# Cross-attention in 32 batch passes: keys in chunks of 128, head pairs split between the two halves of the rows, maxima of four heads in one group of 64x64 matmuls

**Trace summary.** How to read it: one execution, slowest core, us unless ns; L and a number is a source line. 1 busy time by engine, 2 the same in 40 slices (tenths; PEclk the granted TensorE clock), 3 DMA queues, 4 the chain that set the end, 5 groups by cost and what they waited for, 6 DMA issues and landing times. The chain is left out here.

```text
span 1217.8 us, 29266 instructions
## 1 busy us (share of the span) xinstructions
PE 1070.9 (88%) x12104; PEld 741.0 (61%) x12104; DVE 770.5 (63%) x1412; ACT 622.3 (51%) x877; POOL 315.1 (26%) x312
## 2 busy tenths in 40 slices
PE   3259999999999999499965899999999999938998
PEld 2136777777777777245542677777777777824554
DVE  5748777777777774534466777777777777543443
ACT  3025666666666655134441666666666665613443
POOL 5344322433224300300032433234332331010000
PEclk7678999999999999599986999999999999966999
DMA  9966866466654520122157744443444422011221
GB/s 229 198 144 154 177 154 126 116 144 154 156 126 117 138 74 3 36 72 93 62 117 194 194 125 132 131 126 103 128 133 127 125 78 78 3 36 40 89 73 39
DMA packets 111392, 138.23 MB, mean 114 GB/s; under 512 B 16049, under 2 KB 98378, under 8 KB 110812
## 3 DMA queue, kind: packets, MB, share of 16 engines
q1 hardware_dynamic: 109614, 135.77, 43.9%
q0 software_dynamic: 624, 0.17, 0.2%
q10 hardware_dynamic: 1022, 0.40, 0.2%
HBM read 55.86 MB, written 0.67 MB: 46 GB/s over the span
## 5 line engine op out<-in xcount | busy, mean ns | idle before, releaser
L524 DVE TENSOR_REDUCE mx<-bank 112x1 f32<-112x500 f32 x768 | 502.6, 677 | 220.0 <-PE bank L336 218.7
L509 ACT ACTIVATE e_sb<-wide 125x896 f32<-125x896 f32 x384 | 352.2, 918 | 258.4 <-PE wide L372 258.4
L336 PE MATMUL bank<-shared,q_all 102*112 102x500 bf16 x768 | 296.4, 393 | 54.0 <-DMA q_all<-e_sb 20.5
L372 PE MATMUL wide<-q_all,shared 102*125 102x112 bf16 x3072 | 256.9, 227 | 0.7 <-DVE q_all L548 0.7
L769 POOL TENSOR_TENSOR k_f<-k_f,k_hi 128x500 f32<-128x500 f32 x96 | 112.9, 1176 | 473.2 <-ACT k_f L485 473.2
L372 PEld LDWEIGHTS wide<-q_all,shared 102*125 102x125 bf16 x3072 | 208.7, 138 | 30.1 <-DVE q_all L548 1.0
L391 PE MATMUL bank<-e_sb,v_sb 125*32 125x168 f32 x3072 | 190.4, 319 | 6.5 <-issue 6.0
L1079 DVE TENSOR_TENSOR shared<-shared 128x448 f32<-128x448 f32 x128 | 79.5, 625 | 122.5 <-PE wide L1049 105.2
L336 PEld LDWEIGHTS bank<-shared,q_all 102*112 102x112 bf16 x768 | 100.9, 132 | 89.8 <-issue 38.4
L1067 ACT ACTIVATE shared<-bank,b_sb 128x448 f32<-128x448 f32 x128 | 80.5, 634 | 112.7 <-PE bank L1038 103.1
L391 PEld LDWEIGHTS bank<-e_sb,v_sb 125*32 125x32 f32 x3072 | 61.1, 108 | 119.9 <-issue 97.6
(11 more groups left out here) (134 smaller groups left out, 609.1 us busy)
## 6 DMA issues: line engine op xcount, KB each, us to landing
shared<-k_hi SPq DMA_DIRECT2D x288, 125.0 KB, 3.1
shared<-k_mid SPq DMA_DIRECT2D x192, 125.0 KB, 3.1
ctx_sb<-in_ctx_t SPq DMA_DIRECT2D x30, 750.0 KB, 4.8
shared<-k_lo SPq DMA_DIRECT2D x96, 125.0 KB, 3.8
shared<-in_fw SPq DMA_DIRECT2D x32, 256.0 KB, 2.6
shared<-gate_scratch SPq DMA_DIRECT2D x16, 448.0 KB, 3.5
mask_sb<-in_mask SPq DMA_DIRECT2D x54, 109.4 KB
shared<-in_mask SPq DMA_DIRECT2D x4, 1312.5 KB, 25.5
```

The source lines that it names most:

```text
L336: i = nc.tensor.matmul(bank[k % 2][0:TR, 0:TK], q_all[0:rows, p, 2 * S * b:2 * S * b + 2 * S], k_stack[0:rows, b % NK, p, cols], start=Tru ...
L372: i = nc.tensor.matmul(wide[c % 2][0:CK, half, TR * n:TR * n + TR], k_stack[0:rows, b % NK, p, CK * c:CK * c + CK], q_all[0:rows, p, 2 * S ...
L509: nc.scalar.activation(e_sb[0:CK, c % 3, :].rearrange("p (h n) -> p h n", h=2), wide[c % 2][0:CK, :, 0:4 * TR], ACT.Exp, scale=scale_e)\
L524: nc.vector.tensor_reduce(out=mx[:, b % 2, n // PAIRS, n % PAIRS:n % PAIRS + 1], in_=bank[k % 2][0:TR, 0:TK], axis=AX, op=ALU.max).then_in ...
```

**Timings so far.**

| | before |
|---|---|
| time, median of 3 | 1225.84 us (1220.05 to 1231.8) |
| the profiled execution's own time | 1220.41 us |
| its span in the profile | 1217.8 us |
| TensorE matmul busy | 1070.9 us (88%) |
| TensorE weight loads busy | 741.0 us (61%) |
| VectorE busy | 770.5 us (63%) |
| ScalarE busy | 622.3 us (51%) |
| VectorE maxima (L524), 768 | 502.6 us, 677 ns each |
| granted TensorE clock, 80 to 450 us and 660 to 1060 us | 0.98 and 0.99 |
| share of the DMA engines busy in the same stretches | 0.59 and 0.43 |

**Task.**

```
def _L0_xattn_ref(input_Q, input_K, input_V, mask, Wq, bq, Wk, bk, Wv, bv):
    Q = _split_heads(input_Q @ Wq.T + bq)
    K = _split_heads(input_K @ Wk.T + bk)
    V = _split_heads(input_V @ Wv.T + bv)
    scores = -jnp.einsum('bhqd,bhkd->bhqk', Q, K) / np.sqrt(DIM_HEAD)
    scores = scores + mask[:, None, :, :]
    attn = jax.nn.softmax(scores, axis=-1)
    ctx = jnp.einsum('bhqk,bhkd->bhqd', attn, V)
    return ctx.transpose(0, 2, 1, 3).reshape(b, -1, NUM_HEADS * DIM_HEAD)
...
x = x + jnp.tanh(g_xattn[0]) * _L0_xattn_ref(_layernorm(x), ctx_1024, ctx_1024, mask_BxSxS2_ff0, ...)
x = x + jnp.tanh(g_ffn[0]) * _L0_ffn_ref(_layernorm(x), ...)
x = x + jnp.tanh(g_xattn[1]) * _L1_xattn_ref(_layernorm(x), ctx_1024, ..., mask_SxS2_fk0)
x = x + jnp.tanh(g_ffn[1]) * _L1_ffn_ref(_layernorm(x), ...)
```

**Change tried.** Keys go in 11 chunks of 128 and one of 92. Each head of a pair has 64 rows of its own (0 to 63, 64 to 127): 8 groups of 8 rows with six part rows, one shift slot and one mask slot; three of the slots of each kind carry the three parts, the others hold ones on the key side and zeros on the query side. The maxima are made 12 times a batch instead of 24 times: four matmuls of 64 rows, 56 queries and 500 keys, for two pairs of heads, each in its quarter of the array, into two banks of PSUM; VectorE reduces both banks in one instruction of 120 x 2 x 500. The maxima of the batch after next begin at chunk 7 instead of chunk 10. The shift rows are transposed once, copied by ScalarE and brought into the stacked queries by two transfers from ScalarE's queue. The mask rows of a batch take two transfers instead of one, and the ones on the query side are copied in after the mask comparison.

```diff
-CH, CK = 12, 125
+CH, CK = 12, 128
...
+GROUP = 8
+SIDE = GROUP * A
+SHIFT_SLOT, MASK_SLOT = TERMS, TERMS + 1
 NK, NX = 3, 3
-RING_START, RING_STEPS = 29, 25
+STEPS, AHEAD, ROWS_AT = 12, 5, 9
...
+def slot(first, side, i0=0, i1=3):
+    start = SIDE * side + GROUP * i0 + first
+    return slice(start, SIDE * side + GROUP * (i1 - 1) + first + 1, GROUP)
+
+
+def keys(c):
+    return min(CK, S2 - CK * c)
...
-        bank = [es.enter_context(nc.psum_tensor(f"bank{i}", [P, 512], F32)) for i in range(4)]
+        ring = es.enter_context(nc.psum_tensor("ring", [P, 2, 512], F32))
+        bank = [ring[:, 0, :], ring[:, 1, :]] + [es.enter_context(nc.psum_tensor(f"bank{i}", [P, 512], F32))[:, :]
+                                                 for i in (2, 3)]
...
             def max_at(b, n):
-
-                if b == 0:
-                    return n
-                if n < 4:
-                    return 25 + n if b == 1 else RING_START + RING_STEPS * (b - 2) + (20 + n if n < 2 else 21 + n)
-                return RING_START + RING_STEPS * (b - 1) + n - 4
-
-            def turn_at(b):
-
-                if b == 0:
-                    return 24
-                return RING_START + RING_STEPS * (b - 1) + (22 if b < B - 1 else 20)
-
-            RING_ALL = turn_at(B - 1) + 1
+                return STEPS * b + n
+
+            RING_ALL = STEPS * B
 
             def max_steps(b, c):
 
-                if c < 10:
-                    return [(b + 1, 4 + 2 * c + i) for i in range(2) if b + 1 < B]
-                return [(b + 2, 2 * (c - 10) + i) for i in range(2) if b + 2 < B]
+                if b == 0 and c < AHEAD:
+                    return [(1, 2 * c), (1, 2 * c + 1)]
+                b1, n = divmod(STEPS * (b + 1) + AHEAD + c, STEPS)
+                return [(b1, n)] if b1 < B else []
...
+            def ring_at(k):
+                return wide[0] if k < STEPS and k % 2 else ring
+
             def max_scores(pe, b, n, masked):
 
-                th, p, k = n // PAIRS, n % PAIRS, max_at(b, n)
+                th, i, k = n // 4, n % 4, max_at(b, n)
                 if n == 0:
-                    pe.wait_ge(s[f"mask_rows_in{b % NK}"], 16 * (b // NK) + 16 if L == 0 else 16)
+                    pe.wait_ge(s[f"mask_rows_in{b % NK}"], 32 * (b // NK) + 32 if L == 0 else 32)
                     if b < NK:
-                        pe.wait_ge(s[f"ones_in{b}"], 16)
-                if p == 0:
+                        pe.wait_ge(s[f"ones_in{b}"], 48)
+                if i == 0:
                     pe.wait_ge(s[f"stacked{th}"], 16 * TERMS * (b + 1))
                 if b == QB and n == 0:
                     pe.wait_ge(s["q_far_stacked"], 16 * TERMS)
-                if k >= 2:
+                    pe.wait_ge(s["q_ones_far"], 96)
+                if k >= STEPS:
+                    pe.wait_ge(s["ring_done"], k)
+                elif k >= 2:
                     pe.wait_ge(s["ring_done"], k - 1)
                 cols = slice(TK * th, TK * th + TK)
-                rows = MASK_ROW if masked else ROWS
-                i = nc.tensor.matmul(bank[k % 2][0:TR, 0:TK], q_all[0:rows, p, 2 * S * b:2 * S * b + 2 * S],
-                                     k_stack[0:rows, b % NK, p, cols], start=True, stop=not masked)
+                dst = ring_at(k)
+                if masked and i == 0:
+                    wait_mask(pe, b, th)
+                for pp in range(2):
+                    for h in range(2):
+                        side, q0 = slice(SIDE * h, SIDE * h + SIDE), S * (2 * b + h)
+                        m = nc.tensor.matmul(dst[64 * pp:64 * pp + S, h, 0:TK], q_all[side, 2 * i + pp, q0:q0 + S],
+                                             k_stack[side, b % NK, 2 * i + pp, cols], start=True, stop=not masked,
+                                             skip_group_check=masked)
                 if masked:
-                    if p == 0 or n == 4:
-                        wait_mask(pe, b, th)
-                    i = nc.tensor.matmul(bank[k % 2][0:TR, 0:TK],
-                                         ident_q[:, 0:2, :].rearrange("k h q -> k (h q)"),
-                                         mask_sb[:, b % 2, cols], start=False, stop=True)
-                i.then_inc(s["ring_filled"], 1)
-
-            def shift_rows(k):
-                return bank[k % 2][SHIFT_ROW:SHIFT_ROW + 3, 0:4 * TR].bitcast(BF16)
-
-            def max_rows(pe, b):
-
-                k = turn_at(b)
+                    for h in range(2):
+                        m = nc.tensor.matmul(dst[0:64 + S, h, 0:TK],
+                                             ident_m[:, :, :].rearrange("k c q -> k (c q)")[:, 0:64 + S],
+                                             mask_sb[:, b % 2, cols], start=False, stop=True, skip_group_check=True)
+                m.then_inc(s["ring_filled"], 1)
...
+            def turn_shift(pe, b, c):
+
                 pe.wait_ge(s["shift_lo_ready"], b + 1)
-                pe.wait_ge(s["ring_done"], k - 1)
-                for p in range(PAIRS):
-                    i = nc.tensor.transpose(shift_rows(k)[:, TR * p:TR * p + TR], m_part[:, p, :], ident_b[0:TR, 0:TR])
-                i.then_inc(s["ring_filled"], 1)
+                return nc.tensor.transpose(shift_turned(c), m_part[0:64 + S, :, :, :].rearrange("q h t i -> q (h t i)"),
+                                           ident_b[0:64 + S, 0:64 + S])
...
                 if c == 0:
-                    pe.wait_ge(s["ring_done"], turn_at(b) + 1)
+                    pe.wait_ge(s["shift_in"], 32 * (b + 1))
                 if CH * b + c >= 2:
                     pe.wait_ge(s["exp_ready"], CH * b + c - 1)
                 elif c == 1:
                     pe.wait_ge(s["k_f_ready"], 9)
-                if masked and c % 4 == 0:
-                    wait_mask(pe, b, c // 4)
-                rows = MASK_ROW if masked else ROWS
+                if c == ROWS_AT + 2 and b + 1 < B:
+                    pe.wait_ge(s["shift_copied"], b + 2)
+                if masked and c in (0, 3, 7):
+                    wait_mask(pe, b, (c + 1) // 4)
                 for half in range(2):
                     for n in range(4):
                         p = 4 * half + n
                         i = nc.tensor.matmul(
-                            wide[c % 2][0:CK, half, TR * n:TR * n + TR],
-                            k_stack[0:rows, b % NK, p, CK * c:CK * c + CK], q_all[0:rows, p, 2 * S * b:2 * S * b + 2 * S],
+                            wide[c % 2][0:keys(c), half, TR * n:TR * n + TR],
+                            k_stack[:, b % NK, p, CK * c:CK * c + keys(c)],
+                            q_all[:, p, 2 * S * b:2 * S * b + 2 * S],
                             start=(n == 0), stop=(n == 3 and not masked), skip_group_check=True)
                     if masked:
-                        i = nc.tensor.matmul(wide[c % 2][0:CK, half, 0:4 * TR],
-                                             mask_sb[:, b % 2, CK * c:CK * c + CK],
+                        i = nc.tensor.matmul(wide[c % 2][0:keys(c), half, 0:4 * TR],
+                                             mask_sb[:, b % 2, CK * c:CK * c + keys(c)],
                                              ident_q[:, :, :].rearrange("k h q -> k (h q)"),
                                              start=False, stop=True, skip_group_check=True)
+                if c == ROWS_AT and b + 1 < B:
+                    i = turn_shift(pe, b + 1, c)
...
                 for c in range(CH):
                     steps = max_steps(b, c)
                     scores(pe, b, c, masked)
-                    if c == CH - 1 and b + 1 < B:
-                        max_rows(pe, b + 1)
-                    if steps:
-                        max_scores(pe, *steps[0], masked)
                     project_ahead(pe, b, c)
-                    if steps:
-                        max_scores(pe, *steps[1], masked)
+                    for step in steps[:-1]:
+                        max_scores(pe, *step, masked)
                     if c > 0:
                         weigh(pe, b, c - 1)
                     elif b > 0:
                         weigh(pe, b - 1, CH - 1)
+                    for step in steps[-1:]:
+                        max_scores(pe, *step, masked)
...
+            def act_shift(act, b, c):
+
+                nc.scalar.copy(shift_sb[:, 0:64 + S], shift_turned(c)).then_inc(s["shift_copied"], 1)
+                act.wait_ge(s["shift_copied"], b + 1)
+                for h in range(2):
+                    rows = slice(3 * PAIRS // 2 * h, 3 * PAIRS // 2 * (h + 1))
+                    act.dma_start(q_all[slot(SHIFT_SLOT, 0), :, S * (2 * b + h):S * (2 * b + h) + S],
+                                  shift_sb[rows, :].rearrange("r (c q) -> r c q", c=2)[:, :, 0:S])\
+                        .then_inc(s["shift_in"], 16)
...
                 k = max_at(b, n)
                 dve.wait_ge(s["ring_filled"], k + 1)
```

(95 more changed lines are left out.)

104 lines of the change are left out of this document (47 added, 57 removed).

**Outcome.** The edit cost 8.1% of the run time.

The changed kernel takes 1324.08 us, median of 4 runs (1323.15 to 1326.58), against 1225.59 us before (4 runs, 1220.05 to 1231.8): ratio 1.0805, 95% interval 1.0751 to 1.0859, so 98 us slower. The profiled execution has a span of 1324.6 us.

What follows compares the result with a forecast made beforehand. TensorE was taken as the steady-state limit, with ScalarE and layer 0's mask rows giving some gain back. 1226 - 64 (batches) + 12 (starts) = 1174 us, between 1115 and 1228 us.

Steps and rivals of the forecast that it cites:

- A steady chunk on TensorE takes 1.8 us instead of 1.99 us: TensorE per chunk of keys: cheaper maxima and 0.07 us off the scores give about 1.8 us, 21.5 us a batch for 24.
- The quarter-array matmuls of four heads run side by side: Maxima on TensorE: four 500-column matmuls run together like the 32-column weighting matmuls, costing one matmul plus a layout change.
- The rival: Quarter matmuls run one after another, 4 x 0.21 us for 0.53, adding 0.3 us a chunk; slower by over 1%: chance 0.16.
- The group takes 0.40 us for 0.53 us, another change of layout included: Maxima per chunk on TensorE: one group of four quarter-array matmuls, about 0.40 us, replaces two matmuls of 0.22 and 0.31 us.
- ScalarE has 11 us of work in the second half of a batch against TensorE's 10.8 us: Second half of a batch: exps, key copies, a copy and two transfer issues need 11 us of ScalarE, just over TensorE's 10.8.
- Layer 0 waits for mask rows, which leaves 23 us a batch: Maxima at chunk 7, 14 us into the batch, wait for mask rows issued at 12.9 us, needing about 4 us to land.
- Layer 1 near 22 us a batch: Batches of layer 1 take near 22 us, saving 16 x 2.5 us.
- The savings of 1.5 and 2.5 us a batch: Batches of layers 0 and 1: 16 x 1.5 and 16 x 2.5 us saved, 64 us together.
- The starts lose 6 us each: Start of each layer: more rows of ones copied, query ones wait for the mask comparison; about 6 us each, 12 us.

**Why the prediction was wrong.**

The forecast was 1174 us (1115 to 1228), faster; the kernel took 1324 us, 8% slower. The main cause: the change put three sets of transfers where TensorE came to wait for them. Twelve faster chunks gave 1.6 us a batch; the wait for ScalarE took 1.5 to 2.1 us of a batch and the wait for mask rows, in layer 0, 2.5 us, often with TensorE at the 1.2 GHz level behind them; the third set held up the start of each layer. Issuing the shift transfers from SyncE instead of ScalarE alone took 58 us off (1266.0 us); bringing the mask rows in behind the first third of the keys alone took 28 us off (1296.0 us); bringing the ones of the third key buffer in behind the keys of batch 1 alone took 14 us off (1310.2 us); the three together took 108 us off, to 1216.2 us, and left a kernel slightly faster than the one before (ratio 0.992). In that kernel a steady batch takes 24.0 us for 25.1 to 25.6 us before the change, but 38 us are still lost by the ends of the first batches of the two layers; no run isolated what is left there.

- *A steady chunk on TensorE takes 1.8 us instead of 1.99 us.* Right in direction, mis-sized: 1.86 us. The eight score matmuls went from 0.51 to 0.40 us, 50 ns each, a gain of 0.11 us where 0.07 us was estimated; with chunks of 125 in the new kernel they went back to 0.50 us. The Trainium skill (TensorE: Matmul & The Clock Gate, Weight-path perf modes) puts a fast weight load at 128 weights that are not FP32; the runs agree: 137 ns a load at 125 columns, 98 ns at 128, 121 ns at 92.
- *The quarter-array matmuls of four heads run side by side.* Right: four of 500 columns start together and the next scores follow 0.34 us later. The rival (one after another, 4 x 0.21 us, near 1300 us) did not occur. Its price was also added up too low: 0.3 us in each of 384 chunks is 115 us, which with the faster scores and the longer starts gives some 1325 us. That this lies at the measured 1324 us is chance.
- *The group takes 0.40 us for 0.53 us, another change of layout included.* Mis-sized. It takes 0.34 us, but the slot of the projection of values grew from 0.43 to 0.60 us; the weighting with its 32-column layout now follows it directly, where a maxima matmul used to lie between. With chunks of 125 keys before and after, the whole rearrangement was worth 0.05 us a chunk, not 0.13. The Trainium skill (TensorEngine Tiling (Array Packing), Tiling Modes) says that changing the tiling mode drains the engine; these rows fit that, but no run isolated it.
- *ScalarE has 11 us of work in the second half of a batch against TensorE's 10.8 us*, which the forecast let cost some 0.5 us a batch (22 for 21.5 us in layer 1). This is the step that failed most. The sum was about right (six exponentials, three pairs of key copies, the shift copy and the two issues come to 11.0 us) and the question wrong. The 1.54 us of issuing lie between the exponential and the two key copies of chunk 9, and the next key projection needs the one PSUM bank that these copies empty. TensorE stood still for 2.1 us in each batch of layer 1, and then ran for 2.57 us at a granted clock of 0.51. Without the issues on ScalarE the wait was 0.30 us, the clock stayed at 1.00 and layer 1's 16 batches took 377.4 us instead of 417.4.
- *Layer 0 waits for mask rows, which leaves 23 us a batch.* The mechanism was right: 14 us into the batch against 12.9 + 4 us is a wait of some 3 us, and 2.5 us a batch were measured. But it did not bound the batch alone; the wait for ScalarE came on top in the same batch, and the 1.2 GHz level followed nine of the 16 waits of 1.5 us or more between 200 and 450 us. Layer 0's batches took 27.8 us (445.1 / 16).
- *Layer 1 near 22 us a batch.* It was 26.1 us (417.4 / 16); 23.6 us with the shift transfers on SyncE. The savings of 1.5 and 2.5 us a batch also do not follow from the 24 us that the forecast gave a batch before the change; from there to 23 and 22 us they are 1 and 2 us, 48 us in all and not 64. A steady batch before in fact took 25.1 to 25.6 us: not every chunk is as short as the 1.99 us one.
- *The starts lose 6 us each.* Mis-sized: 16.2 and 18.7 us. The ones for two buffers held SyncE's queue for 16.7 and 24.1 us ahead of the keys of batch 1. Moving one of the two buffers behind the keys made each start 10.3 us shorter, but layer 0 lost it again in its first batch, waiting 11.1 us for mask rows that now came behind the moved ones.

In sum 64 us of gain in the batches were forecast, where the profiles show 49.1 + 23.5 = 73 us of loss, and 12 us of loss in the starts, where they show 35 us.

**What to carry to other kernels.**

Before a transfer's issue is put on a computing engine, look at what that engine does next and who waits for it: with one PSUM bank between TensorE and ScalarE, 1.5 us of issuing at the wrong place cost 58 us, although the engine was busy for only half of the span. An average of work over a half batch does not see that; lay the instructions of that one chunk one behind another. When the consumers are moved earlier or become faster, walk through the in-order transfer queue and ask of each entry whether it is still ahead of its new deadline, and price a wait of TensorE of about 2 us with the slow clock that may stand behind it: in layer 1 such a wait of 2.1 us in place of one of 0.3 us made most batches 2.8 to 3.3 us longer. Look at the first batch by itself as well; a transfer that is moved out of the start can be missed there.

**What the runs showed of the hardware that was not expected.**

- A small transfer can take longer to issue than a large one. The two shift transfers of 2.6 KB each held ScalarE 0.77 us each (0.73 us each in layer 0), and SyncE for 1.57 us together when it issued them, where SyncE issued those of 125 KB in 0.63 us each. Transfers of ones into five strided rows took 0.75 to 3.85 us each to issue, those into 16 strided rows mostly 0.6 us (3.79 us once).
- In layer 1 a wait of 2.1 us on a busy TensorE was followed by 2.57 us at a granted clock of 0.51, and so or much alike behind all eleven such waits between 800 and 1100 us; in layer 0 another of 2.1 us was followed by a clock of 1.00. Waits of 0.3 us left it at 1.00.
- Waits hide one another: with the ScalarE wait gone, the wait for mask rows in layer 0 grew from 22.6 to 26.1 us in nine batches, and with the start shortened, layer 0 gave back 10.2 of its 10.3 us. The three edits together gave 108 us where the sum of each alone is 100, though the runs spread by about as much.
